# Centred tokens ahead of the router's gates, mixer_out kept in PSUM, GpSimd's queue reordered, four banks for the MLP

## What was changed

VectorE does `centered`, `token_mean` and `f_low` of group 0 ahead of the gates and probabilities of group 1. `mixer_out` writes over its PSUM input. `LOW_BY_DVE` names the hidden blocks whose low part VectorE makes: 2, 5, 7, 8, 11 and 14, where it was every block with i % 3 == 2; the squares of those blocks stay in PSUM. The MLP has four banks in place of three. w_fc's chunks are taken in the order 0, 2, 1, 3, and TensorE waits for two of them ahead of block 0 and for all four ahead of block 4. GpSimd no longer waits for all tiles of `out2` ahead of the last w_fc chunk; the queues of ScalarE and TensorE are reordered, and three of the six warm-up matmuls between the bus and the MLP are gone.

```diff
...
 NBUF = 3
+WF_ORDER = (0, 2, 1, 3)
+LOW_BY_DVE = (2, 5, 7, 8, 11, 14)
 WARM = 8
...
         O_AT = [(2, 0), (2, D), (3, 0), (0, 0), (0, D)]
-        Y_PARTS = [(0, 0, D, 4), (1, 0, D, 5), (2, 0, D, 0), (3, 0, D, 7), (4, 0, D, 4)]
+        Y_PARTS = [(0, 0, D, 4), (1, 0, D, 5), (2, 0, D, 0), (3, 0, D, 1), (4, 0, D, 4)]
         X_BANKS = [2, 6, 3, 0, 7]
         YT_BANKS = [7, 4, 5, 1, 2]
-        FC_BANKS = [6, 2, 3]
+        FC_BANKS = [6, 2, 3, 7]
         BUS_BANKS = [5, 1]
...
+        def by_dve(n):
+
+
+            return sum(i < n for i in LOW_BY_DVE)
+
         def by_pool(n):
-            return n - n // 3
+            return n - by_dve(n)
...
-            def low_part(w, hi, lo, c, hi_ready, lo_ready):
-                pool.wait_ge(hi_ready, c + 1)
+            def low_part(w, hi, lo, c, n, hi_ready, lo_ready):
+                pool.wait_ge(hi_ready, n + 1)
                 at = slice(c * WC, (c + 1) * WC)
...
-            def wf_low(c):
-                low_part(wf, wf_hi, wf_lo, c, s["wfhi_ready"], s["wflo_ready"])
+            def wf_low(n):
+                low_part(wf, wf_hi, wf_lo, WF_ORDER[n], n, s["wfhi_ready"], s["wflo_ready"])
             def wp_low(c):
-                low_part(wp, wp_hi, wp_lo, c, s["wphi_ready"], s["wplo_ready"])
+                low_part(wp, wp_hi, wp_lo, c, c, s["wphi_ready"], s["wplo_ready"])
...
                 rms_power(t)
-            pool.wait_ge(s["out2_ready"], G_TILES[0])
             wf_low(3)
...
                 add_residual(t)
-            for c in range(4):
-                wp_low(c)
+            wp_low(0)
+            wp_low(1)
+            wp_low(2)
+            wp_low(3)
             hid_low(0)
...
             hid_low(3)
+            hid_low(4)
             rms_power(3)
             rms_power(4)
-            hid_low(4)
             hid_low(6)
...
             add_residual(4)
-            hid_low(7)
             pool.wait_ge(s["theta_ready"], NUM_STEPS)
...
             for i in range(MF, NG * MF):
-                if i % 3 != 2:
+                if i not in LOW_BY_DVE:
                     hid_low(i)
...
                 e.activation(f_hi[:, :, t0:t0 + n], ps_yt(t)[:, :, 0:n], ACT.Copy).then_inc(s["fhi_ready"], 1)
+
+            def wf_high(n):
+                high_part(wf, wf_hi, WF_ORDER[n], s["wfhi_ready"])
...
             normed(4)
+            bus_high(0)
+            bus_high(1)
             take_xt(4)
...
             act.wait_ge(s["f_in"], 16)
-            high_part(wf, wf_hi, 0, s["wfhi_ready"])
-            bus_high(0)
-            bus_high(1)
-            high_part(wf, wf_hi, 1, s["wfhi_ready"])
-            high_part(wf, wf_hi, 2, s["wfhi_ready"])
+            wf_high(0)
+            wf_high(1)
+            wf_high(2)
             router_hidden(1)
             layernorm(0)
-            high_part(wf, wf_hi, 3, s["wfhi_ready"])
+            wf_high(3)
             squares(0)
...
             exp_router(1)
+            exp_arc(1)
             act.wait_ge(s["p_in"], 16)
             high_part(wp, wp_hi, 0, s["wphi_ready"])
-            exp_arc(1)
+            take_row(0)
             exps(1)
-            take_row(0)
             take_v(1)
             high_part(wp, wp_hi, 1, s["wphi_ready"])
-            high_part(wp, wp_hi, 2, s["wphi_ready"])
             f_high(0)
...
             f_high(2)
-            high_part(wp, wp_hi, 3, s["wphi_ready"])
+            high_part(wp, wp_hi, 2, s["wphi_ready"])
             layernorm(3)
             layernorm(4)
+            high_part(wp, wp_hi, 3, s["wphi_ready"])
             for i in range(MF):
...
                 hid_high(i)
-                if i == 1:
+                if i == 2:
                     take_probs(2, 1, 0)
...
                     pe.wait_ge(s["msum_ready"], G_TILES[0])
-                if i >= len(FC_BANKS):
-                    pe.wait_ge(s["square_ready"], i - len(FC_BANKS) + 1)
+                before = i - len(FC_BANKS)
+                if before in LOW_BY_DVE:
+                    pe.wait_ge(s["hidlo_dve"], by_dve(before + 1))
+                elif before >= 0:
+                    pe.wait_ge(s["square_ready"], before + 1)
+                if g == 0 and m % (MF // 2) == 0:
+                    pe.wait_ge(s["wflo_ready"], 2 + 2 * (m // (MF // 2)))
                 for k in range(DF):
...
                         j = MF * g + m
-                        if j % 3 == 2:
-                            pe.wait_ge(s["hidlo_dve"], (j + 1) // 3)
+                        if j in LOW_BY_DVE:
+                            pe.wait_ge(s["hidlo_dve"], by_dve(j + 1))
                         else:
...
             pe.wait_ge(s["lg_added"], NG)
-            image_means(0, [0, 1])
+            image_means(0)
             mixer(1, 0, [4])
-            image_means(0, [2])
+            bus_rows(0)
             values(1)
-            keep_warm(3, 1)
-            bus_rows(0)
             mixer(1, 1, [3])
-            keep_warm(3, 1)
             pe.wait_ge(s["sh_ready"], 2)
...
             pe.wait_ge(s["v_taken"], NG)
-            keep_warm(1, 4)
-            pe.wait_ge(s["wflo_ready"], DF * F // WC)
+            keep_warm(1, 3)
             for i in range(MF):
                 mlp_up(i)
-                if i == 0:
+                if i == 1:
                     arc_transpose(1)
-                if i == 1:
+                if i == 2:
                     transpose_probs(1)
-                if i == 2:
+                if i == 3:
                     context(1)
-                if i == 3:
+                if i == 4:
                     mixer_end(1)
...
                 dve.wait_ge(s["rr_ready"], t + 1)
-                v.scalar_tensor_tensor(rms[0:n, t, :], ps_o(t)[0:n, :], rr[0:n, t:t + 1], w_out[0:n, :],
+                v.scalar_tensor_tensor(ps_o(t)[0:n, :], ps_o(t)[0:n, :], rr[0:n, t:t + 1], w_out[0:n, :],
                                        ALU.mult, ALU.mult).then_inc(s["rms_ready"], 1)
...
                 dve.wait_ge(s["a_ready"], t + 1)
-                v.scalar_tensor_tensor(out2[0:n, t, :], rms[0:n, t, :], 1.0, a[0:n, t, :], ALU.mult, ALU.add,
+                v.scalar_tensor_tensor(out2[0:n, t, :], ps_o(t)[0:n, :], 1.0, a[0:n, t, :], ALU.mult, ALU.add,
                                        accum_out=osum[0:n, t:t + 1]).then_inc(s["out2_ready"], 1)
...
-                if i >= NBUF and (i - NBUF) % 3 != 2:
-                    dve.wait_ge(s["hidlo_pool"], by_pool(i - NBUF + 1))
-                elif i >= NBUF:
-                    dve.wait_ge(s["hidlo_dve"], (i - NBUF + 1) // 3)
-                v.tensor_tensor(square[:, i % NBUF, 0:G_TOKENS[g]], ps_f(i),
-                                relu[:, i % NBUF, 0:G_TOKENS[g]], ALU.mult).then_inc(s["square_ready"], 1)
+                before = i - NBUF
+                if before in LOW_BY_DVE:
+                    dve.wait_ge(s["hidlo_dve"], by_dve(before + 1))
+                elif before >= 0:
+                    dve.wait_ge(s["hidlo_pool"], by_pool(before + 1))
+                to = ps_f(i) if i in LOW_BY_DVE else square[:, i % NBUF, 0:G_TOKENS[g]]
+                v.tensor_tensor(to, ps_f(i), relu[:, i % NBUF, 0:G_TOKENS[g]], ALU.mult).then_inc(s["square_ready"], 1)
...
                 dve.wait_ge(s["hidhi_ready"], i + 1)
-                v.tensor_tensor(hid_lo[:, m, group_span(g)], square[:, i % NBUF, 0:G_TOKENS[g]],
-                                hid_hi[:, m, group_span(g)].bitcast(F32),
+                v.tensor_tensor(hid_lo[:, m, group_span(g)], ps_f(i), hid_hi[:, m, group_span(g)].bitcast(F32),
                                 ALU.subtract).then_inc(s["hidlo_dve"], 1)
...
             arc_probs(0)
+            bus_low(0)
+            bus_low(1)
             gated_context(0)
...
             scan(1, 0)
+            router_hidden(1)
             scan(1, 1)
-            router_hidden(1)
-            bus_low(0)
-            bus_low(1)
             dve.wait_ge(s["b_in"], 16)
...
             arc_shift(1)
+            take_mean(0)
             shift_scores(1)
-            take_mean(0)
-            probs_factors(1)
             row_low(0)
-            router_gates(1)
             for t in TILES_OF[0]:
                 centered(t)
+            f_low(0)
+            f_low(1)
             for t in TILES_OF[0]:
                 token_mean(t)
+            f_low(2)
+            router_gates(1)
             arc_probs(1)
-            f_low(0)
-            f_low(1)
-            f_low(2)
+            probs_factors(1)
             make_probs(1)
...
             hid_low(2)
+            square_of(3)
             gated_context(1)
-            square_of(3)
             square_of(4)
+            square_of(5)
+            hid_low(5)
             rms_arg(3)
             rms_arg(4)
-            square_of(5)
+            square_of(6)
             mixer_out(3)
...
             mixer_add(4)
-            square_of(6)
-            hid_low(5)
             square_of(7)
+            hid_low(7)
             take_mean(1)
...
             spikes(0, 4)
```

(9 more changed lines are left out.)

## What the kernel has to compute

```python
h = tokenizer(x)                       # patches @ W1 + b1, silu, @ W2 + b2
h = h + attention(layernorm(h))
h = h + ffn(layernorm(h))

# the end of attention
out = concat([mixed, xn]) @ mix_w
out = residual + _rms(out, w_norm_out)
summary = out.mean(axis=1, keepdims=True) @ bus_compress      # one per image
published = summary @ bus_publish
aw = softmax(summary @ published.T / sqrt(BUS))               # over that one
out = out + 0.1 * (aw @ published) @ bus_expand

# ffn
y = square(relu(x @ W_fc.T)) @ W_proj.T
for _ in range(5):
    reset = mem > 1
    mem = 0.9 * mem + y - reset
    count += mem > 1
return count / 5
```

## Where the time went without the edit

| | before |
|---|---|
| median of 3 runs | 98.81 us (97.03 to 99.58) |
| profiled execution | 98.05 us, its span 96.3 us |
| busy PE, PEld | 83.0, 71.4 us |
| busy DVE, ACT, POOL | 67.5, 53.4, 47.5 us |
| mean granted TensorE clock | 0.957 |
| chain that ended last | PE 63%, DVE 18%, issue 7%, POOL 5%, ACT 3% |

### One profiled run, no edit

The page is one execution under the profiler, slowest core; times in us unless marked ns, Lnnn a source line. Parts: engine busy times, 40 slices in busy tenths (PEclk is TensorE's granted clock), DMA queues, the critical chain, the costliest instruction groups (busy, mean ns, idle before and its releaser), DMA issues.

```text
span 96.3 us, 1802 instructions
## 1 busy us (share of the span) xinstructions
PE 83.0 (86%) x593; PEld 71.4 (74%) x593; DVE 67.5 (70%) x207; ACT 53.4 (55%) x140; POOL 47.5 (49%) x95
## 2 busy tenths in 40 slices
PE   4999999999999997799908998999459999799910
PEld 1399989969977785689506786999259999799900
DVE  0267759579996699794799846259105998994891
ACT  2568467879774976561605686499206735690000
POOL 7979987400220393649980552365981400464000
PEclk9999999999999999999995899999975999999996
DMA  1999958950000000000000000000000001101011
GB/s 24 367 345 405 432 227 214 425 238 0 0 7 0 0 7 0 0 3 0 0 0 7 0 0 0 0 0 0 0 0 0 10 2 49 51 0 51 7 46 46
DMA packets 2934, 7.13 MB, mean 74 GB/s; under 512 B 449, under 2 KB 1389, under 8 KB 2669
## 3 DMA queue, kind: packets, MB, share of 16 engines
q1 hardware_dynamic: 2517, 6.78, 19.4%
q10 hardware_dynamic: 408, 0.24, 0.9%
HBM read 6.43 MB, written 0.59 MB: 73 GB/s over the span
## 4 chain that ended last, share of the span: by engine, by line
PE 63%; DVE 18%; issue 7%; POOL 5%; ACT 3%; DVEq 1%; POOLq 0%; ACTq 0%
PE bank L981 6%; PE bank L826 6%; PE bank L871 5%; PE bank L846 4%; PE bank L838 4%; PE bank L852 3%; PE bank L818 3%; DVE ssm L1266 3%; PE bank L1049 3%; DVE xhat L1467 3%; PE bank L819 3%; PE bank L820 3%; PE bank L1055 3%; PE bank L1050 3%; PE bank L877 3%
## 5 line engine op out<-in xcount | busy, mean ns | idle before, releaser
L521 POOL TENSOR_TENSOR pw_lo<-square,pw_hi 128x360 fp32r<-128x360 f32 (+1 forms) x11 | 9.7, 890 | 12.5 <-DVE square L1442 12.5
L818 PE MATMUL bank<-wp_lo,pw_hi 128*120 128x256 f32 (+1 forms) x40 | 12.2, 306 | 2.5 <-POOL pw_lo L521 2.5
L819 PE MATMUL bank<-wp_hi,pw_lo 128*120 128x256 f32 (+1 forms) x40 | 11.7, 293 | 0.0
L820 PE MATMUL bank<-wp_hi,pw_hi 128*120 128x256 f32 (+1 forms) x40 | 11.6, 291 | 0.0
L1049 PE MATMUL bank<-f_hi,wf_lo 128*128 128x360 f32 (+1 forms) x32 | 10.2, 330 | 0.6 <-DVE square L1442 0.6
L1442 DVE TENSOR_TENSOR square<-bank,relu 128x360 f32<-128x360 f32 (+1 forms) x16 | 7.2, 451 | 4.3 <-ACT relu L698 4.3
L698 ACT ACTIVATE relu<-bank 128x360 f32<-128x360 f32 (+1 forms) x16 | 6.5, 408 | 6.3 <-PE bank L1055 6.2
L818 PEld LDWEIGHTS bank<-wp_lo,pw_hi 128*120 128x120 f32 (+1 forms) x40 | 7.6, 191 | 2.9 <-POOL pw_lo L521 2.9
L1050 PE MATMUL bank<-f_hi,wf_hi 128*128 128x360 f32 (+1 forms) x32 | 9.2, 301 | 0.0
L508 POOL TENSOR_TENSOR wf_lo<-patches_and_w,wf_hi 128x512 fp32r<-128x512 f32 x4 | 5.3, 1344 | 6.5 <-ACT wf_hi L691 4.7
L472 POOL TENSOR_TENSOR rs<-ve,minus_half 120x2 f32<-120x2 f32 (+1 forms) x5 | 3.5, 702 | 9.4 <-DVE ve L1223 9.4
(11 more groups left out here) (185 smaller groups left out, 233.6 us busy)
## 6 DMA issues: line engine op xcount, KB each, us to landing
patches_and_w<-patches_w_dram SPq DMA_DIRECT2D x5, 308.0 KB, 4.7
patches_and_w<-w_fc_dram SPq DMA_DIRECT2D x1, 1024.0 KB, 5.0
patches_and_w<-w_proj_dram SPq DMA_DIRECT2D x1, 1024.0 KB, 7.1
pack_c<-pack_c_dram SPq DMA_DIRECT2D x1, 832.0 KB, 8.4
patches_and_w<-patches_dram SPq DMA_DIRECT2D x2, 324.0 KB, 6.0
pack_b<-pack_b_dram SPq DMA_DIRECT2D x1, 513.5 KB, 6.9
pack_a<-pack_a_dram SPq DMA_DIRECT2D x1, 384.0 KB, 6.2
out_dram<-a SPq DMA_DIRECT2D x3, 120.0 KB
```

The costliest lines, as they stand in the source:

```text
L521: g_.tensor_tensor(hid_lo[:, m, group_span(g)], square[:, i % NBUF, 0:G_TOKENS[g]], hid_hi[:, m, group_span(g)].bitcast(F32), ALU.subtract ...
L818: mm(out, left[0], right[1], start=start, stop=False)
L819: mm(out, left[1], right[0], start=False, stop=False)
L820: return mm(out, left[0], right[0], start=False, stop=stop)
```

## A guess before measuring

Two TensorE waits, 2.6 us for the centred tokens and 2.3 us for a hidden block's low part, were taken to bound the kernel. 1.9 + 1.8 + 0.5 + 0.3 = 4.5 us off 98.8 gave 94.3 us, range 91.8 to 97.0.

## On the chip

Change in run time: -7.3%.

The changed kernel takes 90.53 us (median of four runs: 90.29, 90.44, 90.63 and [96.76]) against 98.41 us before on the same chip (97.03 to 99.58). In some executions of the kernels here, before and after, the granted clock is lower and the time 1 to 7 us longer (in the three profiles that caught one, TensorE fell to half clock at 40.6, 41.8 and 43.4 us, for 13.7, 10.2 and 3.4 us), so such times stand in square brackets, are left out of every comparison and ratio, and the profile after is one without it. The ratio is 0.9275, 95% interval 0.9156 to 0.9393.

The account below looks back on a forecast made before the run.

Parts of the forecast that it names:

- its two places: TensorE's waits of 2.6 us for the centred tokens and 2.3 us for the last low part of the first hidden block.
- the order on VectorE: Centred tokens moved ahead of the router's gates can start at about 47.1 us, the first up-projection some 3.1 us earlier.
- first wait, less what is given back, up to the first down-projection: TensorE's wait for centred tokens: 3.1 us gained, 1.5 to 2.3 kept as gates and probabilities precede the first square; 1.9 counted.
- second wait, from there to block 7: Block 7's low part moves from GpSimd to VectorE, block 6's ahead of add_residual: most of 2.3 us goes, 1.8 counted.
- clock behind the second wait, from block 7 to the spread of group 1's bus: TensorE runs 10.88 of 11 us at clock 0.85; a shorter wait returns at most 1.6 us, 0.5 counted.
- a wait of 0.6 us for a square, behind that: Fourth bank takes this wait, shifted spike steps let the square start earlier but return before the tail; 0.3 us counted.
- Its worry: With three of six warm-ups gone, TensorE might run the dense stretch at half clock, 7.6 us more, ending at 101.9 us.

## Afterwards

### Why the prediction was too small

The forecast was 94.3 us, range 91.8 to 97.0; the kernel takes 90.53 us against 98.41, ratio 0.9275 (0.9156 to 0.9393). Its direction and its two places were right; two terms of its sum were far too small, and the order on VectorE, which it took for the cure of the first place, turned out not to be needed.

**Main cause of the outcome.** TensorE lost two waits, 2.6 us for the centred tokens of group 0 and 2.3 us for the low part of hidden block 7, and the half clock that came behind them. The profiled spans differ by 7.6 us (96.3 and 88.7), and they part where the forecast put its terms:

| term of the forecast | forecast, us | measured from the two profiles, us |
|---|---|---|
| first wait, less what is given back, up to the first down-projection | 1.9 | 3.50 |
| second wait, from there to block 7 | 1.8 | 2.26 |
| clock behind the second wait, from block 7 to the spread of group 1's bus | 0.5 | 1.49 |
| a wait of 0.6 us for a square, behind that | 0.3 | 0.35 |
| sum | 4.5 | 7.6 |

The forecast was also taken from 98.8 us, the median before; the execution that its rows came from took 98.05 us. That is 0.8 us of the 3.8 by which it was too high.

**The step that failed most: the term of the first wait.** The prediction let the centred tokens start 3.1 us earlier and gave 0.8 to 1.6 back, since gates and probabilities would now delay the first square; it put at nothing the half clock behind this wait and an earlier bus. The start was right: the tokens follow the start of the spread (the matmul that they read) by 0.50 us instead of 3.45, a gain of 2.95. The spread itself came 0.85 us earlier. From the first token tile to block 0 it took 2.73 us instead of 3.20, 0.47 less: TensorE's clock was 0.53 from 50.8 to 54 us before and is 1.00 now. And 0.77 us were given back by the first down-projection, less than forecast. Together that is 3.50. In the kernel before, with throw-away matmuls in the wait, the same transposes and warm-ups up to block 0 took 1.40 us instead of 2.58, so the half clock alone cost about 1.2 us there. Why the spread came earlier was not taken apart. The fourth bank can explain little of the small give-back: block 3, the first up-projection that would have needed a free bank with three, started at 54.40 us, and the first square ended at 54.62.

**The term of the clock.** It failed by the largest factor: 0.5 us were put down for the clock behind the second wait, and it was worth 1.4 to 1.5. The matmuls from block 7 to the spread took 3.50 us at 0.51 before, 2.01 us at 1.00 after, and 2.12 us in the kernel before with throw-away matmuls filling the wait. The prediction read a mean of 0.85 over 11 us, worked out a bound of 1.6 us from it and counted a third; the loss lay whole in 3.5 us, and nearly all of the bound came back. Its worry, that three warm-ups fewer would leave half clock in the MLP, did not come about: in the profile after, no part behind 47 us is below 1.00.

**The first wait: what cured it.** The prediction saw that a gate ran long beside GpSimd's work, but took the new order on VectorE, gates behind the centred tokens, as the cure. Putting the gates first again in the changed kernel left it at 89.4 to 89.8 us, no slower than with them behind. What held VectorE before was GpSimd: a gate of 128x6 elements takes 0.15 to 0.17 us while GpSimd is idle and 1.1 to 1.3 us while GpSimd subtracts w_proj chunks of 128x512, one gate for each subtraction. Delaying only w_proj's high parts on ScalarE, and so GpSimd's subtractions, in the kernel before brought it from 97.7 to 98.6 us down to 95.0 to 95.5 us with VectorE's order untouched. Making them early in the changed kernel, gates first, gave 92.0 to 92.9 us (on another chip) with a wait of 2.2 us. The change does two things here, it moves the gates behind the tokens and it spaces w_proj's high parts between the tokens' steps; the second alone was enough. The first alone was not run; it may have been enough too, since the centred pass does not stretch beside GpSimd. The Trainium skill, page "SBUF — State Buffer", section "SBUF: two separate sides", says that a VectorE operation with two SBUF inputs and a GpSimd operation that reads SBUF exclude one another for a whole instruction. The trace agrees: the gates that add or multiply two SBUF tiles stretch, and `centered`, with one PSUM and one SBUF tile, takes 1.25 to 1.27 us for three tiles with a GpSimd subtraction beside it or without.

**The second wait.** Its 2.3 us went, where 1.8 were counted. With block 7's low part alone put back on GpSimd the kernel takes 92.16 us, 2 us more, and the wait is 0.8 us. That it is not 2.3 again shows that other parts of the change have a share; GpSimd reaches its residual additions 0.9 us before block 4 of the first output tile there and 1.0 us after it before. Which part did that, and how much it is worth, is open.

**What is not settled.** Undoing the collision in the kernel before gave 3 us, and putting block 7's low part back cost 2 us by the times (1.1 by the profiles), of 7 to 8 in all. The remainder, the earlier bus, the fourth bank, w_fc's order and `mixer_out` in PSUM, was not taken apart.

### What to carry to other kernels

When an instruction of a few elements takes as long as a large one on another engine, look at what that engine was doing in the same microsecond before you reorder: moving GpSimd's subtractions by a few microseconds was worth 3 us of 98, and undoing the new order on VectorE cost nothing. Price a wait of TensorE together with the stretch at half clock behind it, read from a narrow window there and not from the mean of a long one; here the second wait of 2.3 us cost 3.8. A variant with the old order in the new kernel is a cheap test of whether the order was the cause.

### What the runs showed of the hardware

- The collision also takes operations with a single tile as input: arc_p (one tile of 6x64 and a scalar for each row) took 1.10 us beside a GpSimd subtraction, as the timeline of the changed kernel with the gates first shows, and 0.24 us without one in the changed kernel. So did sfac (128x3), 0.93 us against 0.23. The two reciprocals beside these subtractions took 0.14 and 0.19 us, as long as without one, and so did a reduction of 128x18 in the kernel before, 0.17 us.

```profile
50.91 1.29 POOL L515 TENSOR_TENSOR wp_lo<-patches_and_w,wp_hi 128x512 fp32r<-128x512 f32 x1 [1.74 <-ACT wp_hi L701]
50.97 0.14 DVE L1354 RECIPROCAL arc_r<-arc_s 6x1 f32<-6x1 f32 x1
51.15 1.10 DVE L1356 TENSOR_SCALAR arc_p<-arc_e,arc_r 6x64 f32<-6x64 f32 x1
...
52.40 1.29 POOL L515 TENSOR_TENSOR wp_lo<-patches_and_w,wp_hi 128x512 fp32r<-128x512 f32 x1 [0.20 <-ACT wp_hi L701]
52.56 0.19 DVE L1286 RECIPROCAL srec<-ssum 128x6 f32<-128x6 f32 x1
52.79 0.93 DVE L1288 TENSOR_SCALAR sfac<-srec,neg_lam 128x3 f32<-128x3 f32 x1
```

- In the kernel before the clock was 0.51 in the 3.5 us behind TensorE's wait of 2.3 us, and 1.00 there with the wait filled by throw-away matmuls; behind a wait of 0.8 us, with block 7's low part back on GpSimd, it stayed at 1.00.
